# A graph layer on one core: 26 instead of 25 batches of edge groups through the dense path

### What is the reference?

```python
# x (6250,128); src, dst, edge_type (206250,), edges sorted by dst; node_type (6250,); 3 types
h = jnp.maximum(_layernorm(x, axis=-1), 0.0)
parts = [jax.nn.relu(h)]
for t in range(3):
    msg = jax.nn.relu(h[src] @ W_e[t].T + b_e[t])
    msg = jnp.where((edge_type == t)[:, None], msg, 0)
    parts.append(jax.ops.segment_sum(msg, dst, num_segments=N))
agg = jnp.concatenate(parts, axis=1)
updated = 0
for t in range(3):
    updated = jnp.where((node_type == t)[:, None], agg @ W_n[t].T + b_n[t], updated)
return x + updated + h
```

### What was edited?

One constant. `ND` becomes 156 (26 batches of six) where it was 150, `NS` 247 where it was 253, and `NQ` 78 where it was 75. The steps over which the dense pieces are spread become 239 where they were 245. Buffers and the code of every engine are the same, apart from lengths that follow from these numbers.

```diff
-BATCHES = 25
+BATCHES = 26
 BG = 6
 ...
 ND = BATCHES * BG
 NS = G - ND          # G = 403
 NQ = T * BATCHES
 ...
 D0, D1 = 1, NS - 8
```

### Where does the old version spend its time?

The page is one execution under the profiler, slowest core; times in us unless marked ns, Lnnn a source line. Parts: engine busy times, 40 slices in busy tenths (PEclk is TensorE's granted clock), DMA queues, the critical chain, the costliest instruction groups (busy, mean ns, idle before and its releaser), DMA issues.

```text
span 1531.7 us, 29017 instructions
## 1 busy us (share of the span) xinstructions
PE 1448.9 (95%) x10069; PEld 1191.1 (78%) x10069; DVE 1096.7 (72%) x3657; ACT 576.5 (38%) x1102; POOL 1107.0 (72%) x1078
## 2 busy tenths in 40 slices
PE   5977999999999989999999999989999999999996
PEld 2446788888888877888888878868888888888884
DVE  7758767777777778777777767777776676767732
ACT  5755333333333344334333333344333333333310
POOL 2548777777777777777777777777777777767760
PEclk9977999999999998999999999999999999999998
DMA  6753122222222332222222212332222222222220
GB/s 225 257 179 81 49 54 56 57 56 52 56 55 56 81 87 69 54 57 54 56 56 54 54 49 54 91 98 52 50 56 65 61 64 56 67 56 61 57 58 26
DMA packets 97813, 110.19 MB, mean 72 GB/s; under 512 B 20719, under 2 KB 78606, under 8 KB 97668
## 3 DMA queue, kind: packets, MB, share of 16 engines
q0 software_dynamic: 32384, 66.39, 17.1%
q1 hardware_dynamic: 64406, 40.93, 8.9%
q10 hardware_dynamic: 878, 1.02, 0.2%
HBM read 89.03 MB, written 19.22 MB: 71 GB/s over the span
## 4 chain that ended last, share of the span: by engine, by line
PE 43%; POOL 39%; issue 12%; DMA 3%; SPq 1%; DVE 1%; ACT 0%; DVEq 0%; ACTq 0%; POOLq 0%
POOL rows L457 39%; PE ps L589 16%; PE ps L575 9%; PE ps L561 6%; PE ps L608 5%; PE ps L508 2%; PE ps L606 2%; DMA rows<-message_table,idx 2%; DMA own_hT<-work 1%; PE ps L506 1%; PE ps L605 1%; DMA work<-message_table 1%; DMA message_table<-work 0%; SPq L357 0%; SPq L351 0%
## 5 line engine op out<-in xcount | busy, mean ns | idle before, releaser
L457 POOL DMA_INDIRECT rows<-message_table,idx x1012 | 1071.7, 1059 | 334.1 <-issue 299.1
L743 ACT CAST arena<-ps 128x500 f16<-128x500 f32 x900 | 473.6, 579 | 818.7 <-PE ps L575 818.6
L589 PE MATMUL ps<-mem,arena 128*120 128x384 bf16 x3675 | 687.7, 330 | 5.4 <-ACT arena L743 5.1
L1007 DVE TENSOR_SCALAR arena<-iota_j,jkey 128x400 bf16<-128x400 f16 (+2 forms) x1800 | 487.5, 331 | 156.6 <-PE ps L575 152.9
L589 PEld LDWEIGHTS ps<-mem,arena 128*120 128x120 f16 x3675 | 482.9, 136 | 98.9 <-issue 6.6
L575 PE MATMUL ps<-arena,lhot 128*128 128x200 bf16 (+2 forms) x3600 | 448.7, 276 | 16.5 <-ACT arena L743 16.0
L575 PEld LDWEIGHTS ps<-arena,lhot 128*128 128x128 bf16 x3600 | 359.3, 107 | 65.8 <-issue 19.3
L1009 DVE TENSOR_TENSOR lhot<-iota_l,lkey 128x512 bf16<-128x512 f16 x450 | 305.3, 679 | 0.0
L561 PEld LDWEIGHTS ps<-onehot,rows 128*128 128x128 f32 x2024 | 255.7, 195 | 47.6 <-DMA rows<-message_table,idx 30.0
L991 DVE TENSOR_TENSOR acc<-ps,acc 128x20 f32 (+1 forms) x703 | 134.8, 192 | 214.3 <-PE ps L561 113.2
L561 PE MATMUL ps<-onehot,rows 128*128 128x27 f32 x2024 | 255.2, 267 | 31.5 <-DMA rows<-message_table,idx 26.7
(11 more groups left out here) (104 smaller groups left out, 336.1 us busy)
## 6 DMA issues: line engine op xcount, KB each, us to landing
rows<-message_table,idx POOLq DMA_INDIRECT x1012
message_table<-work SPq DMA_DIRECT2D x48, 192.0 KB, 2.0
work<-message_table SPq DMA_DIRECT2D x18, 448.0 KB
own_hT<-work SPq DMA_DIRECT2D x49, 64.0 KB, 1.7
work<-own_hT SPq DMA_DIRECT2D x49, 64.0 KB
xr<-own_x SPq DMA_DIRECT2D x48, 64.0 KB
out_dram<-xr SPq DMA_DIRECT2D x48, 64.0 KB
own_x<-arena SPq DMA_DIRECT2D x2, 832.0 KB, 4.2
```

What stands on the lines that cost most here:

```text
L457: pool.indirect_dma_start(out=rows[:, g % SLOTS, u, :], out_offset=None, in_=table_rows, in_offset=bass.IndirectOffsetOnAxis(ap=idx[:, g, ...
L589: m = pe.matmul(psQ[q % 2][0:BG * WG, 0:3 * D], counts[q % 2][:, c * MC + e, :], planes[:, c * MC + e, :, :].rearrange("p v d -> p (v d)") ...
L743: act.copy(counts[q % 2][:, half * HH:(half + 1) * HH, k * WG:(k + 1) * WG], psB[m % 4][:, 0:HH * WG].rearrange("p (h w) -> p h w", w=WG)) ...
L1007: dve.tensor_scalar(jhot[:, i % HOTS, JAT[u]:JAT[u] + HB * w], iota_j[w][:, :], float(t * HB * w), jkey[:, g, u:u + 1], ALU.add, ALU.is_equal)
```

### What were the times without the change?

| | |
|---|---|
| median of 3 | 1530.47 us (1528.2 to 1537.75) |
| profiled execution | 1533.49 us, span 1531.7 us |
| granted TensorE clock, mean | 0.974 |
| TensorE matmul busy | 1448.9 us (95%) |
| VectorE busy | 1096.7 us (72%) |
| ScalarE busy | 576.5 us (38%) |
| GpSimd busy | 1107.0 us (72%) |
| chain that ended last | PE 43%, POOL 39%, issue 12%, DMA 3% |

### Faster or slower?

Run time went up by 1.3%.

| | before | after |
|---|---|---|
| median | 1534.6 us (10 executions, 1528.2 to 1541.64) | 1553.38 us (10 executions, 1548.05 to 1564.85) |
| ratio, 95% interval | | 1.0129 [1.0097, 1.0161] |
| profiled execution | 1533.49 us, span 1531.7 us | 1562.92 us, span 1561.1 us |

The kernel became 1.3% slower, 19 us where 2 us were forecast, just above the range of 1,516 to 1,550. The forecast of 1,532 us was counted from a median of 1,530.47 us of three executions; ten give 1,534.6 us for the same kernel, so 4 us of the distance to 1,553.38 us are the base and not the change.

The account below looks back on a forecast made before the run. GpSimd's gathers were taken to bound the kernel up to 970 us and TensorE's products later. Taking 10 us off before 970 us and adding 13 us behind gave about +2 us net: 1,532 us, range 1,516 to 1,550.

Parts of the forecast that it names:

- What bounds the kernel: Whole loop: GpSimd's indirect gathers set the pace from 200 to 970 us, TensorE's own products from 1,100 to 1,490 us.
- way to the slower side: Before 970 us, bursty row waits cannot be filled; TensorE sets the whole loop, near 1,552 us; slower by over 1%: 0.28.
- +35 us for TensorE: Over the loop: 39 us for 21 product pieces and 18 counts, 1 us for transposes, less 5 us for gathered groups.
- 10 us off up to 970 us: Before 970 us: GpSimd 21 us shorter, TensorE needing 22 us more with 35 to 45 us of waits to fill.
- 13 behind: Behind 970 us: TensorE has nothing to fill and pays its third of the added work, +13 us.
- The 56.7 us of waits for rows: Whole run before the change: TensorE's total waiting for gathered rows, while GpSimd waits for TensorE only 22.5 us.
- VectorE and ScalarE "have room": On VectorE (72% busy) and ScalarE (38%): both have room for 18 more one-hots and casts.

### Why was the prediction wrong: a batch shorter by 6% ran into the turnaround of its PSUM bank?

**The main cause.** With 26 batches a dense batch lasts 3.06 steps instead of 3.27, while VectorE's adds, which free its PSUM bank for the next batch but one, stand three steps behind its end. So 15 first products came up in the step of these adds with only two pieces of dense work ahead of them, where there are always three before. In the trace 13 of them found the adds not done and TensorE stood still for 17.4 us; before, one wait of 0.2 us for the adds is recorded. With the adds moved to the head of the step for just these 15 batches the kernel took 1534.65 us, 1.0011 [0.9987, 1.0036] times the kernel before; with 15 other batches treated alike it took 1555.05 us, 1.0152 [1.0111, 1.0192]. The change itself measured 1.0129 [1.0097, 1.0161]. The stops, with what hangs on them, thus account for 1.0129 - 1.0011 = 1.2%, 18 us of the 19.

**What bounds the kernel: right for before, half said for after.** The forecast said that GpSimd's gathers set the pace up to 970 us and TensorE behind that; the chain that ended last bears it out before, with 39% of the span on GpSimd. For after it let the two meet up to 970 us, and only its way to the slower side had TensorE set the whole loop. That came true: after, GpSimd has 0% of the chain, TensorE waits for rows only at the loop's start, and GpSimd waits for TensorE 82.4 us where it was 22.5.

**The work, +35 us for TensorE against slack in the first two thirds: right in size, with a misread slack.** The forecast took 10 us off up to 970 us and added 13 behind, which makes +3 and was given as about +2. With the stops at the 15 batches taken away, the first two thirds took 920.3 us (before 933.0: -12.7) and the last 464.7 us (before 449.8: +14.9): +2.2 us together, within what one trace of each can tell. The change as made had -1.0 and +21.6 instead. In the last third TensorE's busy time grew by 11.8 us, a third of the 35. The slack was not read so well. The 56.7 us of waits for rows counted most stops twice, once at the weight load (30.0 us) and once at the matmul behind it (26.7 us); of the matmuls' 26.7 us, 8.3 are the loop's first wait, so 18.4 were to be filled. TensorE's recorded idle time in the first two thirds, from all causes, was 41.1 us, and 25.5 with the added work and without the stops. That is 15.6 us less, where some 23 us of added work and 12.7 us of shorter time needed 36. The other 20 us lie in records that count as busy, and no run splits them. The 10 us had been a choice, so the close agreement is in part luck.

**The slack is there once: likely, by the two halves.** Fewer gathers alone (the last six groups left out of the sums) took 1511.29 us, ratio 0.9826 [0.9751, 0.9901]; one more dense batch alone (the first batch added twice) took 1554.75 us, ratio 1.0138 [1.0074, 1.0202], about 21 us for 40 us of TensorE's work. The sum of the two would be 6 us faster (2 us slower by the medians); together they are 19 us slower. The intervals of the halves are 10 to 12 us wide to each side, and that it is TensorE's slack which cannot be used twice is argued, not shown.

**The step that failed: VectorE and ScalarE "have room".** The forecast looked at their busy shares, 72% and 38%, and passed over when VectorE's work has to be done. What VectorE's adds make TensorE wait was put at nothing; it cost 18 us. Room was not the question: a stop of 1.06 us near 1,142 us lay behind six adds of 0.30 us each, queued behind the gathered sum of the same step, with only a product and a count (1.97 us) for TensorE to fill the time. ScalarE's half of the claim was not tried by itself. The number that mattered was 239 steps over 78 batches against a turnaround of three steps, and it stands in the code.

**The strongest way to the slower side had nearly the right time, 1,552 us, by a mechanism wrong in its main part.** It had TensorE set the whole loop, which it does, but because waits for rows come in bursts and cannot be filled. Those waits went: beyond the loop's first, the matmuls have 1.1 us of them after the change. New waits of another kind took their place, so the near hit is luck.

**What a stop costs: about its length, as far as can be told.** The page gives 14.2 us of the products' waits to VectorE's adds. Two stops of the same kind, of 2.85 and 1.05 us, stand under other names, and four waits of 0.15 to 0.19 us stayed when the others went. The stops that were taken away thus fell by 16.0 us (from 17.4 to 1.4), and they are worth 18 us (some 6 us to each side, from the two intervals). Loop against loop, TensorE's idle time fell by 10.2 us, since other stops grew, and its busy time by 8.3 us. After the stop of 2.42 us, seven products took 2.21 us where 1.15 is usual, at a granted clock of 0.57 over those 3 us; that alone is 1 us. The rest of the busy time is not explained.

**What stays open.** Moving all batches' adds to the head of the step gave 1.0036 [1.0002, 1.0071] with 26 batches and cost 25 batches 1.0074 [1.0042, 1.0105], with VectorE standing 170.0 us for the transposes; putting each batch's first six product pieces one place later in the list of dense work gave 1.011 with either number of batches, though with 26 it cut the products' waits for the adds to 3.0 us. Why these two orders cost what they do was only partly seen.

### What carries over to other kernels?

When a change moves work between two engines that are both near full, price it by what the slower one has left to fill, and count that slack once. Then look at every double buffer whose period the change shortens: compare the new period, in steps of the static order, with the number of steps from the buffer's last write to its release, since a busy share of 72% says nothing about that. With two banks, just one batch lies between the last write of one batch and the first write of the next but one, and it came down from 3.27 to 3.06 steps against a turnaround of three. Where the period comes down to the turnaround, move the release earlier for just the batches that collide: that brought the kernel here from 1.3% to 0.1% above its start, while moving it for all batches cost the kernel with 25 of them 0.7%.

Read the stops of an engine by what had just ended when they end, and not by the name beside them alone: two of 13 stops here were under another name. And do not add up the waits of weight loads and of matmuls, since most stops are recorded at both.

### What did the runs show that had not been expected?

A stop of TensorE of 2.42 us was followed by a lower granted clock: 0.57 on average from 605 to 608 us, with products at 316 ns a matmul, where they take 164 ns at 2.4 GHz. Behind five stops of 1.05 to 1.41 us (at 860, 877, 894, 1,123 and 1,142 us) it was 1.00 over the next 3 us. And an engine's order costs time with unchanged work: VectorE's adds placed first in every step made the kernel with 25 batches 0.7% slower.
